# A cross-attention and quantised feed-forward kernel: other PSUM banks, another order of the projection, and another rounding of reciprocals

## What was changed

The sums and the spread reciprocals of the last chunk get PSUM banks that the scores leave free, and the last weight transposes the bank of the other sums; the waits change with them. The first chunk of the first tile's projection comes ahead of the third spread, the first tile is finished ahead of the third weight transposes, and the first transposed token tile stands inside the last tile's projection, in place of two dummy matmuls. VectorE rounds the reciprocals by a maximum of the tensor with itself in place of a copy. Block scales, rounding, low parts and residuals are reordered on VectorE and ScalarE, and GpSimd's last rescaling stands ahead of all bias additions.

```diff
@@ banks
-        bank_wfT = bank[5]
-        bank_ex = bank[6]
-        bank_sum = bank[7]
+        bank_wfT = (bank[5], bank[5], bank[5], bank[7])
+        bank_ex = (bank[6], bank[6], bank[6], bank[3])
+        bank_sum = (bank[7], bank[7], bank[7], bank[2])
@@ GpSimd
             x_rescale(3)
+            x_times(3)
             add_bias(0)
-            x_times(3)
             add_bias(1)
@@ ScalarE
             negate_max(0)
-            round_to_grid(1)
             wo_high(0)
             queries_hi(3)
+            round_to_grid(1)
...
             weighed_values(0)
+            wf_hi_part(0)
             round_to_grid(2)
-            wf_hi_part(0)
-            round_to_grid(3)
             exps(2)
             weighed_values(1)
             wf_hi_part(1)
+            round_to_grid(3)
...
             attn_high(3)
-            wf_hi_part(2)
...
             centre(0)
+            wf_hi_part(2)
             centre(1)
+            round_to_grid(TILES)
             wf_hi_part(3)
-            round_to_grid(TILES)
             centre(2)
@@ VectorE
                 row_maxima(c - 1, 3)
-                w_scales(c)
+                if c == 2:
+                    w_scales(1)
             for i in range(TILES):
                 row_maxima(3, i)
+            w_scales(2)
...
-                nc.vector.reciprocal(rec[:, c, :], bank_sum[:, 0:P]).then_inc(rec_ready, 1)
+                nc.vector.reciprocal(rec[:, c, :], bank_sum[c][:, 0:P]).then_inc(rec_ready, 1)
                 dve.wait_ge(rec_ready, c + 1)
-                nc.vector.tensor_copy(rec_hi[:, c, :], rec[:, c, :]).then_inc(rec_hi_ready, 1)
+                nc.vector.tensor_tensor(rec_hi[:, c, :], rec[:, c, :], rec[:, c, :], ALU.max).then_inc(rec_hi_ready, 1)
...
             reciprocals(0)
             wf_lo_part(0)
+            w_scales(3)
             reciprocals(1)
...
-            wf_lo_part(2)
             residual(0)
             x1_mean(0)
-            residual(1)
-            x1_mean(1)
+            x1_stats(0)
             x_amax(0)
             x_scl(0)
             x_rscl(0)
-            x1_stats(0)
+            residual(1)
+            x1_mean(1)
             x1_variance(0)
+            wf_lo_part(2)
             x_amax(1)
...
             x_rscl(2)
+            x_lo(0)
             residual(3)
             x1_mean(3)
             x1_stats(2)
             x1_variance(2)
-            x_lo(0)
...
             x_lo(1)
+            x_lo(2)
             output(0)
-            x_lo(2)
+            x_lo(3)
             output(1)
-            x_lo(3)
             output(2)
@@ TensorE, sum_up
-                else:
+                elif c < KC - 1:
                     pe.wait_ge(rec_ready, c)
@@ spread_reciprocals
+                elif c < KC - 1:
+                    pe.wait_ge(attn_ready, c)
                 else:
-                    pe.wait_ge(attn_ready, c)
+                    pe.wait_ge(probs_ready, 2 * KC)
@@ wf_rows
+                elif i < TILES - 1:
+                    pe.wait_ge(wf_lo, i)
                 else:
-                    pe.wait_ge(wf_lo, i)
+                    pe.wait_ge(rec_ready, KC - 1)
@@ project
-                        pe.wait_ge(attnT_lo[0], 2)
...
-                if 2 in chunks:
-                    pe.wait_ge(attnT_lo[0], 3)
+                if i == 2 and chunks[0] == 0:
+                    pe.wait_ge(rec_ready, KC)
+                if i == TILES - 1 and chunks[0] == 0:
+                    pe.wait_ge(attn_ready, KC)
                 if 3 in chunks:
                     pe.wait_ge(attnT_lo[1], 1)
+                else:
+                    pe.wait_ge(attnT_lo[0], chunks[-1] + 1)
@@ order of TensorE
                 sum_up(c)
+                if c == KC - 1:
+                    project(0, range(0, 1))
                 spread_reciprocals(c - 1)
                 weigh(c)
...
-            project(0, range(2))
+            project(1, range(0, 1))
+            project(0, range(1, 2))
             spread_reciprocals(3)
-            project(1, range(2))
+            project(1, range(1, 2))
+            project(2, range(0, 1))
             project(0, range(2, 3))
+            project(0, range(3, KC))
             wf_rows(2)
-            project(0, range(3, KC))
             project(1, range(2, KC))
-            project(2, range(KC))
+            project(2, range(1, KC))
             wf_rows(TILES - 1)
-            project(3, range(KC))
+            project(3, range(2))
             xdT_rows(0)
-            keep_warm(2, bank[0])
+            project(3, range(2, KC))
             feed_forward(0, 0)
```

More of the change, by code:

```diff
@@ L541, in wf_hi_part @@
                 act.wait_ge(deqT_full, i + 1)
-                copy(wf[0][:, :, col(i)], by_chunk(bank_wfT), wf_hi)
+                copy(wf[0][:, :, col(i)], by_chunk(bank_wfT[i]), wf_hi)
             def weighed_values(c):
@@ L731, in wf_lo_part @@
                 dve.wait_ge(wf_hi, i + 1)
-                lo(wf[1][:, :, col(i)], by_chunk(bank_wfT), wf[0][:, :, col(i)], wf_lo)
+                lo(wf[1][:, :, col(i)], by_chunk(bank_wfT[i]), wf[0][:, :, col(i)], wf_lo)
             queries_lo(0)
@@ L764, in divide @@
                 dve.wait_ge(pv_ready, c + 1)
-                nc.vector.tensor_tensor(attn[:, c, :], attn[:, c, :], bank_ex, ALU.mult).then_inc(attn_ready, 1)
+                nc.vector.tensor_tensor(attn[:, c, :], attn[:, c, :], bank_ex[c], ALU.mult).then_inc(attn_ready, 1)
             def attn_hi(c):
@@ L1031, in sum_up @@
                     for j in range(HPC):
-                        last = nc.tensor.matmul(bank_sum[rows(j), 0:P], slot_ones[:, t, :],
+                        last = nc.tensor.matmul(bank_sum[c][rows(j), 0:P], slot_ones[:, t, :],
                                                 probs(c * HPC + j)[:, col(t)], start=t == 0, stop=t == SLOTS - 1,
@@ L1042, in spread_reciprocals @@
                     pe.wait_ge(v_ready, 1)
-                else:
-                    pe.wait_ge(attn_ready, c)
-                nc.tensor.matmul(bank_ex, same_head[:].rearrange("p j d -> p (j d)"),
+                elif c < KC - 1:
+                    pe.wait_ge(attn_ready, c)
+                else:
+                    pe.wait_ge(probs_ready, 2 * KC)
+                nc.tensor.matmul(bank_ex[c], same_head[:].rearrange("p j d -> p (j d)"),
                                  rec_wide[c % 2][:].rearrange("p t q -> p (t q)"), start=True,
@@ L1053, in wf_rows @@
                     pe.wait_ge(negmax_ready, PAIRS)
-                else:
-                    pe.wait_ge(wf_lo, i)
-                transpose_chunks(bank_wfT, dequantised(i)).then_inc(deqT_full, 1)
+                elif i < TILES - 1:
+                    pe.wait_ge(wf_lo, i)
+                else:
+                    pe.wait_ge(rec_ready, KC - 1)
+                transpose_chunks(bank_wfT[i], dequantised(i)).then_inc(deqT_full, 1)
             def project(i, chunks):
```

## What the kernel has to compute

```python
def reference(x, ctx, mask, W_Q, W_K, W_V, W_O, weight, bias):   # x (2, 2048, 512), ctx (2, 128, 512)
    n = layernorm(x)
    Q, K, V = split_heads(n @ W_Q), split_heads(ctx @ W_K), split_heads(ctx @ W_V)   # 16 heads of 32
    scores = einsum('bhqd,bhkd->bhqk', Q, K) / sqrt(32)
    attn = softmax(where(mask, -inf, scores))
    x = x + merge_heads(einsum('bhqk,bhkd->bhqd', attn, V)) @ W_O
    # blocks of 32 along a row: scale = max|block| / 7.5, each value to the nearest of the FP6 grid, times scale
    xd, wd = mx_quantize_dequantize(layernorm(x)), mx_quantize_dequantize(weight)
    return x + xd @ wd.T + bias
```

## Where the time went without the edit

| | before |
|---|---|
| median of 3 runs (lowest to highest) | 87.07 us (86.27 to 87.59) |
| profiled execution: time, span of the slowest core | 86.06 us, 84.4 us |
| spans of the 8 cores | 83.3 to 84.4 us |
| granted TensorE clock of the cores | 0.996 to 1.000 |
| TensorE busy | 76.5 us (91%), 521 matmuls |
| VectorE busy | 63.2 us (75%) |
| GpSimd busy | 45.7 us (54%) |
| ScalarE busy | 37.6 us (45%) |
| chain that ended last | TensorE 52%, DMA 11%, GpSimd 9%, ScalarE 8%, VectorE 7%, issue 5% |

### Profiler output for the unedited kernel

How to read it: one execution, slowest core, us unless ns; L and a number is a source line. 1 busy time by engine, 2 the same in 40 slices (tenths; PEclk the granted TensorE clock), 3 DMA queues, 4 the chain that set the end, 5 groups by cost and what they waited for, 6 DMA issues and landing times.

```text
span 84.4 us, 1436 instructions; the slowest of 8 cores (83.3 to 84.4 us)
## 1 busy us (share of the span) xinstructions
PE 76.5 (91%) x521; PEld 53.0 (63%) x521; DVE 63.2 (75%) x138; ACT 37.6 (45%) x58; POOL 45.7 (54%) x65
## 2 busy tenths in 40 slices
PE   2899957999999998999999997999999989999970
PEld 1457656988676883547373743456888766787760
DVE  2458959698999995995756989953799999706840
ACT  3301322772024149756998785242255366051100
POOL 6502402059993609998054057341017978999920
PEclk9999999999999999999999999999999999999999
DMA  0999989899896100000000000000000000001252
GB/s 9 253 185 261 306 236 355 252 337 318 271 356 70 35 0 0 0 0 0 0 8 0 0 0 8 0 0 0 0 0 4 4 8 0 0 0 73 103 224 98
DMA packets 5305, 7.96 MB, mean 94 GB/s; under 512 B 306, under 2 KB 2610, under 8 KB 5298
## 3 DMA queue, kind: packets, MB, share of 16 engines
q1 hardware_dynamic: 5296, 7.87, 32.7%
q10 hardware_dynamic: 2, 0.00, 0.0%
HBM read 6.82 MB, written 1.05 MB: 93 GB/s over the span
## 4 chain that ended last, share of the span: by engine, by line
PE 52%; DMA 11%; POOL 9%; ACT 8%; DVE 7%; issue 5%; SPq 2%; POOLq 2%; DVEq 0%
DMA x<-in_x 11%; PE scores L878 10%; PE scores L952 9%; PE scores L1001 4%; PE bank L970 4%; PE bank L871 4%; PE scores L942 3%; PE bank L986 3%; POOL xnT_lo L430 3%; PE scores L1100 3%; PE bank L1100 3%; ACT wv_raw L537 3%; PE bank L1032 2%; POOL x L459 2%; PE bank L924 2%
## 5 line engine op out<-in xcount | busy, mean ns | idle before, releaser
L705 DVE TENSOR_REDUCE row_max<-bank 128x4 f32<-128x512 f32 x16 | 9.9, 668 | 0.0
L348 POOL TENSOR_TENSOR rstd<-veps,mhalf 128x1 f32<-128x1 f32 x8 | 4.4, 552 | 8.4 <-DVE veps L620 8.4
L970 PE MATMUL bank<-k_diag,q 128*128 128x512 f32 x16 | 7.7, 490 | 0.0
L397 POOL TENSOR_TENSOR wf_raw<-grid,scl 128x512 f32<-128x512 fp8e4 x4 | 4.2, 1049 | 6.4 <-ACT grid L505 6.4
L386 POOL TENSOR_TENSOR ratio<-wq_raw,rscl 128x512 f32<-128x512 f32 x4 | 4.2, 1052 | 5.7 <-DVE rscl L722 5.7
L430 POOL TENSOR_TENSOR xnT_lo<-xn,xnT_hi 128x512 fp32r<-128x512 f32 x3 | 3.9, 1284 | 6.1 <-DVE xnT_hi L769 3.2
L878 PE MATMUL scores<-wo_hi,xnT_hi 128*128 128x512 f32 x16 | 6.7, 420 | 0.2 <-issue 0.2
L878 PE MATMUL scores<-wo_hi,xnT_lo 128*128 128x512 f32 x16 | 6.3, 394 | 0.0
L878 PE MATMUL scores<-wo_lo,xnT_hi 128*128 128x512 f32 x16 | 6.3, 394 | 0.0
L360 POOL TENSOR_TENSOR k_diag<-k,head_rows 128x512 fp32r<-128x512 f32 x4 | 4.2, 1054 | 3.9 <-ACT k L485 3.9
L885 PE MATMUL bank<-warm_tile 128*128 128x512 bf16 x9 | 4.7, 619 | 1.5 <-DVE warm_tile L634 1.5
(11 more groups left out here) (131 smaller groups left out, 203.6 us busy)
## 6 DMA issues: line engine op xcount, KB each, us to landing
x<-in_x SPq DMA_DIRECT2D x4, 256.0 KB, 5.5
wk_raw<-in_L_xattn_W_K SPq DMA_DIRECT2D x2, 512.0 KB, 9.4
wf_raw<-in_L_ffn_weight SPq DMA_DIRECT2D x1, 1024.0 KB, 12.4
wv_raw<-in_L_xattn_W_V SPq DMA_DIRECT2D x1, 1024.0 KB, 12.1
wo_raw<-in_L_xattn_W_O SPq DMA_DIRECT2D x1, 1024.0 KB, 14.3
out_x<-x SPq DMA_DIRECT2D x3, 256.0 KB, 2.0
wq_raw<-in_L_xattn_W_Q SPq DMA_DIRECT2D x2, 256.0 KB, 9.7
wq_raw<-in_L_xattn_W_Q SPq DMA_DIRECT2D x1, 512.0 KB, 10.0
```

Source lines behind the costliest of these rows:

```text
L397: nc.gpsimd.tensor_tensor(blocks(dequantised(m)), blocks(grid[:, m % 2, :]), per_block(scl[:, m, :] if m < TILES else dscl[:, m - TILES, : ...
L705: nc.vector.tensor_reduce(row_max[:, i, c // 2, c % 2:P:DH], bank_mx[n % 3].rearrange("p (h k) -> p h k", k=P), AX_X, ALU.max).then_inc(mx ...
L970: nc.tensor.matmul(bank_mx[n % 3], q2[:, 0, c, col(i)], k_diag[:, c, :, :].rearrange("p h k -> p (h k)"), start=True, stop=True).then_inc( ...
```

## Forecast, written ahead of the run

No one engine was taken to bound the kernel, but a chain of waits from the softmax sums to GpSimd's nearly gapless queue. Bias additions 0.5 us earlier plus 0.7 behind them gave 87.07 - 1.2 = 85.87 us, range 84.4 to 87.0.

## Measured

The kernel now needs 0.55% more time.

| | before | after |
|---|---|---|
| median of 22 runs each (lowest to highest) | 86.50 us (85.52 to 88.66) | 86.64 us (86.17 to 88.66) |
| ratio to before, 95% interval | | 1.0055 (1.0030 to 1.0079) |
| span of the slowest core | 84.4 us (core 0) | 85.6 us (core 6) |
| first scores matmul to first residual, 8 cores | 26.49 to 26.53 us | 26.48 to 26.50 us |
| first scores matmul to the end, 8 cores | 50.78 to 51.15 us | 51.83 to 52.02 us |

The kernel became about half a per cent slower. The ratio is not the quotient of the two medians: it leaves out executions in a slower state, in which some cores get a lower clock. Cores reach the attention at different times (the first scores matmul begins at 32.4 to 33.6 us before and at 31.7 to 33.8 after), so the comparison goes by distances from that matmul, which agree from core to core.

What follows compares the result with a forecast made beforehand.

Steps and rivals of the forecast that it cites:

- the rounding of the last reciprocals: Ahead of GpSimd's token tiles: as a maximum of two tensors it would take 0.35 us, not 1.13, saving 0.8.
- the weight scales: On VectorE: the block now ahead of the second reciprocals would use up what ScalarE's earlier last query copy gives.
- the projection: Ahead of the first residual: third weight transposes (0.60) and their low part's subtraction (0.69) leave its way, counted as 1.1 us.
- what comes behind: After GpSimd's first tile: bias additions would end only 0.5 us earlier, and the feed-forward behind them would give another 0.7.
- GpSimd's first token tile: Start of GpSimd's work on the token tiles: would come about 1.9 us earlier than 62.97.

## Review

### Why the prediction was wrong

The main cause: several VectorE operations that begin while a GpSimd operation runs stand still until it is done (a meeting, below). The change left one such meeting in place, at the rounding of the last reciprocals, where the forecast saw a gain of 0.8 us, and made others, of which two delay the end: the second step of the second reciprocals (1.02 us in place of 0.35) and the scaling of the third tile's block maxima (0.92 in place of 0.17). With the GpSimd operation moved out of the way of the last rounding and the block maxima kept in PSUM, the changed kernel took 0.984 of the time of the kernel before (0.974 to 0.993); as it was, it took 1.0055 (1.0030 to 1.0079).

Forecast were 85.9 us, 1.2 under before; measured were 86.64 against 86.50, inside the range but on the other side. That the figure came so near is luck in part: over 22 runs the kernel before took 0.57 us less than the 87.07 that the forecast set out from. By the profile of core 0 the change lost 0.5 us where 1.2 were to be gained. Of these 1.7 us, 0.9 is the rounding (0.8 to be gained, 0.13 lost), 0.4 the weight scales (as much to be lost as ScalarE gives; 0.5 gained, 0.9 lost), 0.1 the projection (1.1 and 0.98 gained) and 0.3 what comes behind (0.7 and 0.97 lost).

- **The rounding of the last reciprocals would fall from 1.13 us to 0.35: wrong, and the step that failed.** The maximum of two tensors took 1.26 us. The forecast took the 1.13 for the cost of a copy, though the trace of before has the same copy three times at 0.23; over the copy of 1.13, begun at 52.42, lay a GpSimd subtraction from 52.20 to 53.47 us. The maximum meets the same subtraction. With that subtraction held back until the reciprocals were spread, and the projection's pieces reordered, the maximum took 0.29 us and the first residual came 0.93 us earlier; from GpSimd's last low part of the attention to that residual it stayed 1.75 us, so the gain is not the projection's. The Trainium skill, in "SBUF — State Buffer", section "Who interferes with whom", says that a VectorE instruction with two SBUF inputs contends with a GpSimd instruction that reads SBUF, and that a copy in a two-port mode contends with GpSimd too. This trace agrees, with 1.26 us for the maximum and 1.13 for the copy, though the copy's mode does not show in it. By that rule the maximum could not help. A source in PSUM was not tried for the rounding.

- **The third weight transposes and the subtraction for their low part, out of the first tile's way, would bring its residual 1.1 us nearer: right.** From the end of GpSimd's last low part of the attention to the first residual the kernel took 60.04 - 57.31 = 2.73 us before and 59.17 - 57.42 = 1.75 after, 0.98 less.

- **The block of weight scales ahead of the second reciprocals would cost what ScalarE's earlier query copy gives: the size was off, with a meeting that was not foreseen.** From the last query matmul to the first scores matmul 0.5 us were saved. The block delayed the second reciprocals by only 0.17 us against the first scores matmul, but it also delayed GpSimd's rescaling of the weight, which then ran over the second step of these reciprocals: 1.02 us in place of 0.35. The last rounding thus began 0.89 us later against that matmul, and GpSimd's last low part 1.0 later, which took back all that the projection gave. So GpSimd's first token tile, forecast 1.9 us earlier, began 29.45 us after the first scores matmul against 29.42 before. With the block ahead of the first reciprocals, that step was 0.35 again, but only 0.54 us came back at the first residual (cores 4 to 7; 0.32 on core 0, where TensorE's granted clock was still 0.81 behind the first scores matmul), as the third rounding took 0.61 in place of 0.29 in a meeting of its own.

- **Behind GpSimd's first tile 1.4 us would be lost up to the end of the bias additions, and 0.7 won back behind them: the sizes came near, but by other causes, which is luck.** From GpSimd's first tile to the end of the bias additions it was 80.67 - 62.97 = 17.70 us before and 81.41 - 62.12 = 19.29 after, 1.59 more; the last output addition then began about 0.4 us behind them, against 1.15 before. But VectorE's low part of the first transposed tile did not wait for that tile, as was forecast (it began without idle time and took 0.63 us), and GpSimd waited for ScalarE only 0.18 us ahead of its last rescaling. From the first residual to the end the kernel took 24.36 us before and 25.33 after, 0.97 more. Of this, 0.43 (0.37 to 0.86 over the eight cores) is the scaling of the third tile's maxima, 0.92 us beside a GpSimd rescaling where it took 0.17 before: with the maxima in PSUM it took 0.17 and the end came that much earlier. The bias additions behind the last rescaling cost nothing: with the first of them put back ahead of it the stretch was 0.33 us longer on core 0 and changed by -0.11 to +0.25 on cores 4 to 7.

- **What stays open:** the other 0.5 us of that stretch. With the maxima in PSUM the last residual still began 35.99 us after the first scores matmul, against 34.75 before; in the trace two operations newly stand between the first residual and the last in VectorE's queue, a low part of the weight (0.68) and the low part of the first transposed tile (0.63). With the latter alone put back behind the third tile's variance, the end was 0.85 us later, since the feed-forward waited for it and another scaling met GpSimd. The place of the former was not tried.

### What to carry to other kernels

A duration several times that of the same operation elsewhere in the trace may be a wait and not a cost, as the copy's 1.13 us against 0.23 was: look first at what the other engines run at that moment, and ask whether the new form would be free of it. When orders change on VectorE and GpSimd, look for new overlaps, as a gain ahead of them can be lost in the next meeting (0.93 us gained, 0.15 kept here). A small operand kept in PSUM took its reader out of such a meeting (0.92 us to 0.17).

### What was not expected of the hardware

A scaling of 128x16 elements takes 0.17 us alone; begun 0.15 us into a GpSimd operation it took 0.92, and 0.17 again when its source lay in PSUM. Not every VectorE operation that reads SBUF stands still. A scaling of 128x1 elements took 0.15 us in the kernel after in the middle of the GpSimd operation from 62.12 to 63.17 us (timeline, VectorE):

```profile
62.63 0.15 DVE L798 TENSOR_SCALAR nmean<-row_sum 128x1 f32<-128x1 f32 x1
```

In the kernel before, block maxima and statistics of a whole tile began inside the GpSimd operations from 62.97 to 64.02 and from 65.33 to 66.38 us and kept their usual length (timeline, VectorE):

```profile
63.77 0.68 DVE L710 TENSOR_REDUCE amax<-wq_raw 128x16 f32<-128x512 f32 x1
...
65.60 0.68 DVE L800 BATCH_NORM_STATS2 stats<-x 128x6 f32<-128x512 f32 x1
```

All eight cores show the same meetings: in the kernel after the last rounding took 1.26 us on each, the second step of the second reciprocals 1.02 and the third tile's scaling 0.92 to 0.93.
